# A macaron of expert layers and attention on one core: later downs signalled by bank, part of the last units on other engines, one normalisation spread over the stream

## The chip, the core and the metric

One core of a Trainium2 chip runs the whole program in one launch. TensorE multiplies into PSUM (eight banks of 128 x 512 float32), VectorE and ScalarE read PSUM and write to SBUF, GpSimd computes in SBUF alone, and SyncE issues most of the transfers. The metric is the device time of one execution in microseconds, taken as the median of several runs.

## The reference

The input is 1024 tokens of 256 numbers (4 x 256 x 256). Six layers follow, each added to the tokens: an expert layer of the first kind, a small attention over rows, the first kind again, then an expert layer of the second kind, causal attention with 16 heads, and the second kind again. Each takes the layer norm of the tokens. The second kind, which the change concerns, is this:

```python
gate = xt @ wg                                   # 8 experts
top_val, top_idx = jax.lax.top_k(gate, 4)
gs = jax.nn.softmax(top_val, axis=-1)
gs_eff = jnp.ones_like(gs) + gs - jax.lax.stop_gradient(gs)
h = jax.nn.relu(jnp.einsum('nd,ehd->neh', xt, w1))   # 256 -> 128 per expert
out_all = jnp.einsum('neh,eoh->neo', h, w2)          # 128 -> 256
out_k = jnp.take_along_axis(out_all, top_idx[:, :, None], axis=1)
out = jnp.einsum('nk,nko->no', gs_eff, out_k)        # x = x + 0.5 * out
```

The attention between its two uses has key and value from a 128-wide latent, heads of 16, a linear bias and a softmax over 256 keys.

## The kernel before

Tokens lie in SBUF as eight tiles of 128 x 256 (`x`). They are worked on in two blocks of four tiles (`BT` = 4), block 0 and block 1. To stay near float32, every product is three: each operand is split into a rounded high part and a low rest, and `split3` (lines 792 to 795) issues high by high, high by low and low by high.

Each engine has its own instruction list, written out by hand, and semaphores between them. There is no scheduler: what stands in the code is the order on each engine, and an engine waits at the head of its list.

**The second expert layer** computes all eight experts for all tokens and weighs them. A block is eight units (one per expert), numbered n = 0 to 31 over the program: blocks 0 and 1 before the attention are units 0 to 15, those after it 16 to 31. One unit is: an up product on TensorE (six products of 128 x 512); the ReLU on ScalarE, once as the value and once rounded (`hidden`, lines 1557 and 1558); the low rest on GpSimd (`hidden_lo`, line 697); the down product `down1` on TensorE, four tiles of tokens with three products each into two PSUM banks, two tiles to a bank; and the accumulation `acc1` on VectorE (line 2236), for each of the four tiles one instruction that multiplies PSUM by the expert's weight of each token (`aff`) and adds it to `x`. The down of unit n is issued two units after its up, and waits until the accumulation of unit n - 2, which used the same two banks (4 and 5, or 6 and 7), is done. `down1` signals the semaphore `down1_ready` once, with its last product; `acc1` waits for that, ScalarE and GpSimd wait for it before they overwrite a hidden part. After the last up, the downs of units 30 and 31 are issued (`left_downs`). After the second tile of the last unit VectorE releases the store of two tiles, after the last tile the final one.

**The attention's stream** is a loop over steps s = 0 to 77 (`for s in range(4 * HEADS + SUM)`, on TensorE, ScalarE and VectorE alike), over 64 pairs of sequence and head. In step s TensorE multiplies scores of head s (lines 1231 and 1234), VectorE adds the bias and takes the minima (2319), and seven steps later TensorE multiplies the scores the other way round (`scores_t`, 1263 and 1265), ScalarE takes the exponential (`probs`, 1688, into `pbt`), GpSimd masks it (711). Head h of `scores_t` waits for the exponential of head h - 2. Every four heads TensorE turns the shifts (`shift_turn`, 1246), which ScalarE copies (1681), multiplies probabilities by values (`pv`, 1282), and ScalarE copies the result (`out_t`, 1695); now and then a tile is turned back, normalised and projected (1297, 1304, 793 to 795 with `wa`).

In step 57 VectorE takes the statistics of block 0 for the layer norm of the next expert layer, GpSimd makes the scale and the shift, and in step 61 (`LN_STEPS[1]`) ScalarE writes the four normalised tiles `z` (`normalise`, line 1387), behind the exponential of that step. TensorE transposes them in step 66 (line 808, `Z_STEP`), in step 67 ScalarE rounds the transposes (`zh`, 1394).

Of the kernel before, what the change touches and what calls it, by code (L numbers as in the profile page):

```python
# [17 lines left out]
ALU = mybir.AluOpType  # L18
# [4 lines left out]
D = 256  # L23
TOKENS = 1024
TILES = TOKENS // P
BT = 4
BLK = BT * P
KC = D // P
E = 8
# [42 lines left out]
HALVES = SLOTS // HALF  # L72

# [8 lines left out]
def program(nc, x_in, w0, w1, wr, pre, posts, att0, r0, ident_in, cap_in, iota_in, wa, rows_in, bias_in, split_out, z_rows, y_rows,  # L82
            out,
            stages=STAGES):
    with ExitStack() as ctx:
# [157 lines left out]
        down1_s = sem("down1_ready")  # L243
        lgt_ps_s = sem("logits_t_in_psum")
# [107 lines left out]
        f0, norms = blocks["ffn0"], len(NORMS)  # L352
        routed = {}
# [81 lines left out]

        def first_later(n):

            return f0 and n < U1
# [14 lines left out]
        def down_base(n):  # L453

            if not f0 or n < 2:
                return 6 - 2 * (n % 2)
            return 2 if n == 2 else 4 + 2 * (n % 2)
# [168 lines left out]
        def _(pool):  # L626
# [48 lines left out]
            def hidden_lo(st, b):  # L675
# [5 lines left out]
                for c in range(U1):  # L681
# [13 lines left out]
                    if n >= NA and not (first_later(n) and n >= 6):  # L695
                        pool.wait_ge(down1_s, n - NA + 1)
# [3 lines left out]
                    if st.k + b == 1 and c >= U1 - WL and "attn1" in stages:  # L700
                        i = c - (U1 - WL)
                        cols = slice(i * WA // WL, (i + 1) * WA // WL)
                        if i == 0:
                            pool.wait_ge(wah_s, 1)
                        nc.gpsimd.tensor_tensor(wa_l[:, cols], wa_raw[:, cols], wa_h[:, cols].bitcast(F32),
                                                ALU.subtract).then_inc(wal_s, 1)

# [45 lines left out]
            for st in plan:  # L753
                for b in range(2):
                    if st.kind == "ffn1":
                        if before(st, b) == "ffn0":
                            gather_all(f0 - 1)
                        hidden_lo(st, b)
                    elif st.kind == "ffn0":
# [31 lines left out]
        def _(pe):  # L791
# [315 lines left out]
            def down1(n):  # L1107
                c, (hi, lo) = n % U1, hidden_parts(n)
                pe.wait_ge(al1_s, n + 1)
                if f0 and NA <= n < NA + 2:  # L1110
                    pe.wait_ge(acc_s, E + n - 2)
                elif n >= (NA if f0 else 2):
# [11 lines left out]
                mm.then_inc(down1_s, 1)  # L1124
# [242 lines left out]
        def _(act):  # L1367
# [14 lines left out]
            def normalise(p):  # L1382
# [3 lines left out]
                for t in range(BT):  # L1386
                    a = nc.scalar.activation(z2[:, b, t, :], x[:, BT * b + t, :], ACT.Identity, bias=shift_z[:, t:t + 1],  # L1387
                                             scale=zs[:, t:t + 1])
                a.then_inc(z_s, 1)
# [157 lines left out]
            def hidden(n):  # L1547
# [3 lines left out]
                if n >= NA and not (first_later(n) and n >= 6):  # L1551
                    act.wait_ge(down1_s, n - NA + 1)
# [29 lines left out]

            def ffn1(st):
                p, k = st.p, st.k
                for b in range(2):
# [3 lines left out]
                    for c in range(U1):  # L1589
# [19 lines left out]
                        if fb == 1 and c == 4 and "attn1" in stages:  # L1609
                            act.wait_ge(sel_in_s, 32)  # L1610
                            nc.scalar.activation(pad[K_ROWS:P, :], rows_raw, ACT.Copy).then_inc(rows_s, 1)

# [25 lines left out]
            def attn1(st):  # L1638
# [16 lines left out]
                for s in range(4 * HEADS + SUM):  # L1655
# [8 lines left out]
                    if s == LN_STEPS[1]:  # L1664
                        normalise(p + 2)
# [59 lines left out]
        def _(dve):  # L1725
# [499 lines left out]
            def acc1(n):  # L2225
                fb, e = divmod(n, U1)
                b, base, total = fb % 2, down_base(n), E + n
                dve.wait_ge(down1_s, n + 1)
# [5 lines left out]
                for t in range(BT):  # L2234
                    xt = x[:, BT * b + t, :]
                    i = V.scalar_tensor_tensor(xt, ps[:, base + t // 2, (t % 2) * D:(t % 2 + 1) * D],  # L2236
                                               aff[:, b, t, e:e + 1], xt, ALU.mult, ALU.add)
                    if t == 1 and n == U1 * blocks["ffn1"] - 1:
# [224 lines left out]
```

## Time and profile before

| | |
|---|---|
| three timed runs | 504.17, 506.76, 507.1 us, median 506.76 |
| profiled execution | 502.75 us, span 500.8 us |
| mean granted TensorE clock | 0.991 of full |
| TensorE busy | 459.9 us (92%) |
| VectorE busy | 363.4 us (73%) |
| ScalarE busy | 270.7 us (54%) |
| GpSimd busy | 155.9 us (31%) |

The span runs from the first instruction to the last; the execution's time has a little more around it. PE stands for TensorE, DVE for VectorE, ACT for ScalarE, POOL for GpSimd. In a timeline row the first number is the start in us, the second the length; instructions of one kind that follow each other are one row with their count behind an x; square brackets at the end give the time for which the engine stood idle before the row and what ended that. The granted clock is a share of 2.4 GHz; 0.50 is 1.2 GHz.

### The profile page before, as it was taken

How to read it: one execution, taken by the hardware profiler on the slowest of the kernel's cores; microseconds unless marked ns; L12 is line 12 of the kernel's file. 1: busy time of each engine (PE TensorE's matmuls, PEld its weight loads, DVE VectorE, ACT ScalarE, POOL GpSimd, SP SyncE). 2: the span in 40 equal slices, each digit the busy share in tenths (PEclk: the TensorE clock that was granted, in tenths of full speed). 3: DMA queues.
4: the chain of work that ended last, by engine and by line, in shares of the span. 5: the costliest groups of instructions: out<-in, count | busy, mean ns of one | idle time of the engine just before them, and what ended most of it. 6: DMA issues, size and time to landing. Idle time of an engine off the chain costs nothing. (4 is left out here: it accounts for less than half of the span.)

```text
span 500.8 us, 9620 instructions
## 1 busy us (share of the span) xinstructions
PE 459.9 (92%) x3062; PEld 394.1 (79%) x3062; DVE 363.4 (73%) x1196; ACT 270.7 (54%) x599; POOL 155.9 (31%) x221
## 2 busy tenths in 40 slices
PE   1999999999999999999999887999689998799996
PEld 1788888899888898887988766888568777678885
DVE  4668798768456887367885488898398878359685
ACT  3657643455544855445755486364547666644531
POOL 2001000341007710046410436358014334325352
PEclk9999999999999999999999999999899999899999
DMA  6333350033223342142434312671777220000101
GB/s 204 113 93 95 92 193 1 33 116 99 82 88 103 106 131 81 50 146 80 138 89 136 116 41 96 73 112 27 260 202 247 72 65 1 1 2 2 42 1 42
DMA packets 35328, 45.96 MB, mean 92 GB/s; under 512 B 4401, under 2 KB 27825, under 8 KB 35281
## 3 DMA queue, kind: packets, MB, share of 16 engines
q1 hardware_dynamic: 31920, 38.55, 27.0%
q0 software_dynamic: 2304, 6.29, 4.0%
q10 hardware_dynamic: 1056, 0.52, 0.4%
q8 instruction: 26, 0.43, 0.4%
q14 instruction: 22, 0.17, 0.1%
HBM read 26.47 MB, written 16.25 MB: 85 GB/s over the span
## 5 line engine op out<-in xcount | busy, mean ns | idle before, releaser
L793 PE MATMUL ps<-zh,w0u_h 128*128 128x512 f32 x160 | 65.2, 407 | 1.8 <-ACT zh L1394 1.5
L794 PE MATMUL ps<-zh,w0u_l 128*128 128x512 f32 x160 | 63.4, 396 | 0.0
L795 PE MATMUL ps<-zl,w0u_h 128*128 128x512 f32 x160 | 63.3, 396 | 0.0
L2236 DVE SCALAR_TENSOR_TENSOR x<-ps,aff,x 128x256 f32<-128x256 f32 x128 | 53.0, 476 | 10.0 <-PE ps L795 8.3
L793 PE MATMUL ps<-w0d_h,ah 128*128 128x256 f32 (+1 forms) x205 | 58.1, 284 | 0.4 <-DVE al L1902 0.2
L795 PE MATMUL ps<-w0d_l,ah 128*128 128x256 f32 (+1 forms) x205 | 57.2, 279 | 0.0
L794 PE MATMUL ps<-w0d_h,al 128*128 128x256 f32 (+1 forms) x205 | 57.1, 279 | 0.0
L697 POOL TENSOR_TENSOR al<-act,ah 128x512 fp32r<-128x512 f32 x27 | 35.0, 1295 | 45.5 <-ACT ah L1558 43.9
L2319 DVE CUSTOM_DVE_ANT_0 ps<-ps,bias 128x256 f32<-128x256 f32 (+1 forms) x128 | 42.4, 384 | 7.5 <-PE ps L1234 6.6
L711 POOL TENSOR_SCALAR_AFFINE_SELECT pbt<-pbt 128x256 f32<-128x256 f32 x64 | 25.9, 409 | 59.9 <-ACT pbt L1688 59.5
L1423 ACT ACTIVATE gel<-ps 128x512 f32<-128x512 f32 x40 | 23.9, 598 | 36.1 <-PE ps L795 36.0
L793 PEld LDWEIGHTS ps<-w0d_h,ah 128*128 128x128 f32 x205 | 38.5, 188 | 3.1 <-issue 2.0
L723 POOL DMA_INDIRECT z_rows<-z,slots_u x24 | 25.6, 1066 | 44.9 <-DVE slots_u L1956 38.5
L794 PEld LDWEIGHTS ps<-w0d_h,al 128*128 128x128 f32 x205 | 38.5, 188 | 1.1
L1890 DVE TENSOR_TENSOR act<-gel,ps 128x512 f32<-128x512 f32 x40 | 27.3, 682 | 16.0 <-ACT gel L1423 16.0
L793 PE MATMUL ps<-w_h,ah 128*128 128x256 f32 x120 | 34.5, 287 | 4.7 <-DVE x L2236 3.1
L795 PEld LDWEIGHTS ps<-w0d_l,ah 128*128 128x128 f32 x205 | 38.5, 188 | 0.0
L650 POOL TENSOR_SCALAR zs_e<-mv 128x4 f32<-128x4 f32 x12 | 2.5, 210 | 114.7 <-DVE mv L1774 114.6
L793 PEld LDWEIGHTS ps<-zh,w0u_h 128*128 128x128 f32 x160 | 30.8, 193 | 8.8 <-ACT zh L1394 1.8
L1688 ACT ACTIVATE pbt<-ps 128x384 f32<-128x384 f32 x64 | 30.6, 493 | 11.1 <-PE ps L1265 10.4
L1557 ACT ACTIVATE act<-ps 128x512 f32<-128x512 f32 x32 | 19.0, 594 | 32.3 <-PE ps L795 30.6
L1435 ACT ACTIVATE ah<-act 128x512 fp32r<-128x512 f32 x40 | 25.1, 628 | 20.8 <-DVE act L1890 20.0
(240 smaller groups left out, 1354.9 us busy)
## 6 DMA issues: line engine op xcount, KB each, us to landing
stage<-in_w_dram SPq DMA_DIRECT2D x16, 384.0 KB, 3.1
stage<-z_rows SPq DMA_DIRECT2D x21, 256.0 KB, 2.9
y_rows<-tmp SPq DMA_DIRECT2D x21, 256.0 KB, 2.1
qs<-split_out SPq DMA_DIRECT2D x24, 128.0 KB, 2.6
ks<-split_out SPq DMA_DIRECT2D x48, 64.0 KB, 2.4
stage<-in_w_dram SPq DMA_DIRECT2D x8, 256.0 KB, 3.0
z_rows<-tmp SPq DMA_DIRECT2D x1, 1920.0 KB, 8.3
ks<-pad SPq DMA_DIRECT2D x6, 256.0 KB, 9.3
```

Source lines behind the costliest of these rows:

```text
L697: nc.gpsimd.tensor_tensor(lo, act32[:, n % 2, :], hi.bitcast(F32), ALU.subtract).then_inc(al1_s, 1)
L711: nc.gpsimd.affine_select(both, both, pattern=[[0, 2], [1, P]], compare_op=ALU.is_ge, fill=0.0, base=0, channel_multiplier=-1).then_inc(ca ...
L723: nc.gpsimd.indirect_dma_start(z_rows, bass.IndirectOffsetOnAxis(ap=slots_u[:, fb % 2, t, r:r + 1], axis=0), z2[:, fb % 2, t, :], None).th ...
L793: pe.matmul(o, lh, rh, start=start, stop=False, **kw)
L794: pe.matmul(o, ll, rh, start=False, stop=False, **kw)
L795: return pe.matmul(o, lh, rl, start=False, stop=stop, **kw)
L1423: nc.scalar.activation(gel[:, n % 2, :], ps[:, 2 * (n % 2), :], ACT.Gelu_apprx_tanh).then_inc(gelu_s, 1)
L1435: nc.scalar.activation(dst, src, ACT.Copy).then_inc(ah_s, 1)
L1688: nc.scalar.activation(pbt[:, hd // GROUP % 2, hd % GROUP, :], ps[:, turned_bank(hd), 0:3 * P], ACT.Exp, scale=-1.0).then_inc(exp_s, 1)
L1890: V.tensor_tensor(act32[:, n % 2, :], gel[:, n % 2, :], ps[:, 2 * (n % 2) + 1, :], ALU.mult)\
L2236: i = V.scalar_tensor_tensor(xt, ps[:, base + t // 2, (t % 2) * D:(t % 2 + 1) * D], aff[:, b, t, e:e + 1], xt, ALU.mult, ALU.add)
L2319: i = V.tensor_tensor_reduce(s, s, bias[:, cols], 1.0, FAR, ALU.add, ALU.min, nmin[:, hd // GROUP % 2, c, j:j + 1])
```

## The change

Four edits, in the second expert layer and the attention's stream.

1. `down1` signals twice, with the last product of each bank. `acc1` waits for the first signal ahead of its first tile and for the second ahead of its third. Others that waited for the down wait for twice the count.
2. In units 29 and 30 (the two ahead of the last) the fourth tile is not accumulated by VectorE: after its last hidden part ScalarE multiplies it by the expert's weight from PSUM into `tmp` (`weigh_shared`), and GpSimd adds that to `x` (`add_shared`). VectorE's third tile, in the same bank, waits for ScalarE's read; its fourth tile of unit 31 waits for both adds.
3. The last down (unit 31) writes banks 2 and 3 instead of 6 and 7, and waits for the hidden part that had read bank 2 rather than for the accumulation of unit 29.
4. In the stream, `normalise` writes one tile in each of the steps 61 to 64 instead of four in step 61; the signal goes with the fourth.

```diff
+SHARED = 2
+        def shared(n):
+            return units1 - 1 - SHARED <= n < units1 - 1
@@ down_base
+            if n == units1 - 1:
+                return 2
             return 2 if n == 2 else 4 + 2 * (n % 2)
@@ GpSimd
-                        pool.wait_ge(down1_s, n - NA + 1)
+                        pool.wait_ge(down1_s, 2 * (n - NA + 1))
+            def add_shared(n):
+                i = n - (units1 - 1 - SHARED)
+                pool.wait_ge(weighted_s, i + 1)
+                if i:
+                    pool.wait_ge(share_s, i)
+                else:
+                    pool.wait_ge(acc_s, E + n)
+                xt = x[:, TILES - 1, :]
+                nc.gpsimd.tensor_tensor(xt, xt, tmp[:, n % 2, :], ALU.add).then_inc(share_s, 1)
@@ TensorE, down1
                 if f0 and NA <= n < NA + 2:
                     pe.wait_ge(acc_s, E + n - 2)
+                elif n == units1 - 1:
+                    pe.wait_ge(ah1_s, n - 1)
                 elif n >= (NA if f0 else 2):
                     pe.wait_ge(acc_s, E + n - 1)
...
-                mm.then_inc(down1_s, 1)
+                    if t % 2:
+                        mm.then_inc(down1_s, 1)
@@ ScalarE
-            def normalise(p):
+            def normalise(p, tiles=range(BT)):
...
-                for t in range(BT):
+                for t in tiles:
...
-                a.then_inc(z_s, 1)
+                if BT - 1 in tiles:
+                    a.then_inc(z_s, 1)
...
+            def weigh_shared(n):
+                act.wait_ge(down1_s, 2 * (n + 1))
+                act.wait_ge(tk, TK * (routed["ffn1", n // U1] + 1))
+                nc.scalar.activation(tmp[:, n % 2, :], ps[:, down_base(n) + 1, D:2 * D], ACT.Copy,
+                                     scale=aff[:, n // U1 % 2, BT - 1, n % U1:n % U1 + 1]).then_inc(weighted_s, 1)
...
-                    if s == LN_STEPS[1]:
-                        normalise(p + 2)
+                    if LN_STEPS[1] <= s < LN_STEPS[1] + BT:
+                        normalise(p + 2, (s - LN_STEPS[1],))
@@ VectorE, acc1
-                dve.wait_ge(down1_s, n + 1)
...
                 for t in range(BT):
+                    if t % 2 == 0:
+                        dve.wait_ge(down1_s, 2 * n + t // 2 + 1)
+                    if t == 2 and shared(n):
+                        dve.wait_ge(weighted_s, n - (units1 - 1 - SHARED) + 1)
+                    if t == BT - 1 and shared(n):
+                        continue
+                    if t == BT - 1 and n == units1 - 1:
+                        dve.wait_ge(share_s, SHARED)
```

The order on ScalarE in the stream, around step 61, before. `pbt` is an exponential, `z` a normalised tile, `ah`, `act` and `qs` are copies, `zh` the rounded transposes.

```order
391 L1688 ACTIVATE pbt<-ps 128x384
392 L1681 ACTIVATE qs<-ps 32x512
393 L1688 ACTIVATE pbt<-ps 128x384
394 L1387 ACTIVATE z<-x,shift_z,zs 128x256 x4
395 L1688 ACTIVATE pbt<-ps 128x384
396 L1699 ACTIVATE ah<-ps 128x256
397 L1688 ACTIVATE pbt<-ps 128x384
398 L1695 ACTIVATE act<-ps 128x256
399 L1688 ACTIVATE pbt<-ps 128x384
400 L1681 ACTIVATE qs<-ps 32x512
401 L1688 ACTIVATE pbt<-ps 128x384 x3
```

The same place on ScalarE with the change:

```order
392 L1719 ACTIVATE qs<-ps 32x512
393 L1726 ACTIVATE pbt<-ps 128x384
394 L1414 ACTIVATE z<-x,shift_z,zs 128x256
395 L1726 ACTIVATE pbt<-ps 128x384
396 L1414 ACTIVATE z<-x,shift_z,zs 128x256
397 L1737 ACTIVATE ah<-ps 128x256
398 L1726 ACTIVATE pbt<-ps 128x384
399 L1414 ACTIVATE z<-x,shift_z,zs 128x256
400 L1733 ACTIVATE act<-ps 128x256
401 L1726 ACTIVATE pbt<-ps 128x384
402 L1414 ACTIVATE z<-x,shift_z,zs 128x256
403 L1719 ACTIVATE qs<-ps 32x512
```

Each of the next three exponentials now has one tile ahead of it where the first had four, and the fourth tile stands ahead of the shift copy `qs`.

The order on VectorE at the end of the program, units 30 and 31, before, with the semaphores that a row waits for:

```order
923 L2236 SCALAR_TENSOR_TENSOR x<-ps,aff,x 128x256 [waits moe_accumulated,down1_ready]
924 L2236 SCALAR_TENSOR_TENSOR x<-ps,aff,x 128x256 x3
925 L2236 SCALAR_TENSOR_TENSOR x<-ps,aff,x 128x256 [waits moe_accumulated,down1_ready]
926 L2236 SCALAR_TENSOR_TENSOR x<-ps,aff,x 128x256 x3
927 L2243 MEMSET mark 128x1 [waits moe_accumulated]
```

The end with the change, units 29 to 31:

```order
979 L2281 SCALAR_TENSOR_TENSOR x<-ps,aff,x 128x256 [waits down1_ready,moe_accumulated]
980 L2281 SCALAR_TENSOR_TENSOR x<-ps,aff,x 128x256
981 L2281 SCALAR_TENSOR_TENSOR x<-ps,aff,x 128x256 [waits last_tile_weighted,down1_ready]
982 L2281 SCALAR_TENSOR_TENSOR x<-ps,aff,x 128x256 [waits down1_ready,moe_accumulated]
983 L2281 SCALAR_TENSOR_TENSOR x<-ps,aff,x 128x256
984 L2281 SCALAR_TENSOR_TENSOR x<-ps,aff,x 128x256 [waits last_tile_weighted,down1_ready]
985 L2281 SCALAR_TENSOR_TENSOR x<-ps,aff,x 128x256 [waits down1_ready,moe_accumulated]
986 L2281 SCALAR_TENSOR_TENSOR x<-ps,aff,x 128x256
987 L2281 SCALAR_TENSOR_TENSOR x<-ps,aff,x 128x256 [waits down1_ready]
988 L2281 SCALAR_TENSOR_TENSOR x<-ps,aff,x 128x256 [waits last_tile_shared_added]
989 L2288 MEMSET mark 128x1 [waits moe_accumulated]
```

Twelve instructions of three units are ten; each unit has a wait between its second and third tile, and the last tile one for GpSimd.

## Rows read from the trace of the kernel before

**Rows 1.** Chain of waits, last step (start, us, engine and tile, line).

```profile
496.47 1.66 DVE x L2236 x4
```

**Rows 2.** Timeline of ScalarE around the normalisation, 427 to 436.

```profile
427.26 2.06 ACT L1387 ACTIVATE z<-x,shift_z,zs 128x256 f32<-128x256 f32 x4
429.23 0.47 ACT L1688 ACTIVATE pbt<-ps 128x384 f32<-128x384 f32 x1
...
431.88 0.59 ACT L1681 ACTIVATE qs<-ps 32x512 fp32r<-32x512 f32 x1 [0.88 <-PE ps L1246]
...
433.59 0.49 ACT L1688 ACTIVATE pbt<-ps 128x384 f32<-128x384 f32 x1 [0.60 <-PE ps L1265]
435.96 0.49 ACT L1688 ACTIVATE pbt<-ps 128x384 f32<-128x384 f32 x1 [1.88 <-PE ps L1265]
```

**Rows 3.** Timeline of TensorE in the last third of the stream.

```profile
429.84 0.30 PE L1263 MATMUL ps<-qs,ks 128*128 128x128 f32 x1 [1.64 <-ACT pbt L1688]
...
430.80 1.05 PE L1246 MATMUL ps<-ident,macc 128*128 128x128 f32 x4
...
433.49 1.18 PE L1282 MATMUL ps<-pbt,va 128*32 128x256 f32 x16
434.60 1.10 PE L808 MATMUL ps<-ident,z 128*128 128x128 f32 x8
...
438.63 0.86 PE L1282 MATMUL ps<-pbt,va 128*32 128x256 f32 x16
...
441.69 1.09 PE L1297 MATMUL ps<-ident,act 128*128 128x128 f32 x8 [0.50 <-ACT act L1695]
```

**Rows 4.** Busy time by stretch: PE, PEld, DVE, ACT, POOL, granted clock, DMA share, GB/s.

```profile
300.00:303.00 3.00, 1.43 (x10) 1.13 (x9) 2.32 (x4) 2.60 (x10) 1.72 (x2) 1.00 0.00 0
351.00:354.00 3.00, 0.65 (x3) 0.19 (x1) 1.46 (x3) 2.91 (x6) 0.20 (x1) 1.00 0.89 328
...
428.00:431.00 3.00, 1.18 (x7) 0.84 (x7) 1.40 (x7) 3.00 (x8) 0.82 (x2) 0.96 0.00 0
431.00:434.00 3.00, 3.00 (x20) 2.55 (x23) 0.42 (x1) 1.49 (x3) 0.82 (x2) 0.50 0.00 0
```

**Rows 5.** Timeline of TensorE, the last downs.

```profile
491.92 0.28 PE L795 MATMUL ps<-w_l,ah 128*128 128x256 f32 x1
...
492.63 0.28 PE L795 MATMUL ps<-w_l,ah 128*128 128x256 f32 x1
...
494.75 0.36 PE L793 MATMUL ps<-w_h,ah 128*128 128x256 f32 x1 [0.43 <-DVE x L2236]
```

**Rows 6.** The accumulation's line: ns min/median/max, and its waits (us, times).

```profile
L2236 DVE SCALAR_TENSOR_TENSOR x<-ps,aff,x x128: 451/474/485, 307.7 to 497.7; 128x256 f32<-128x256 f32 x128
its engine sat idle before it (us, times) until:
  PE ps L795: 8.3, 8
```

**Rows 7.** Timelines of VectorE at 341 and TensorE at 362.

```profile
341.14 1.66 DVE L2236 SCALAR_TENSOR_TENSOR x<-ps,aff,x 128x256 f32<-128x256 f32 x4 [1.13 <-PE ps L795]
...
362.43 0.39 PE L1231 MATMUL ps<-ks,qs 96*128 96x256 f32 x1 [1.29 <-DMA ks<-split_out]
```

**Rows 8.** Timeline of VectorE, minima of two heads, a wait between them.

```profile
426.27 0.14 DVE L2319 DVE_READ_ACCUMULATOR2_ANT nmin<- 128x1 f32 x1
426.27 0.46 DVE L2319 CUSTOM_DVE_ANT_0 ps<-ps,bias 128x256 f32<-128x256 f32 x1
```

**Rows 9.** Timeline of VectorE, the last three units.

```profile
492.95 5.18 DVE L2236 SCALAR_TENSOR_TENSOR x<-ps,aff,x 128x256 f32<-128x256 f32 x12 [1.14 <-PE ps L795]
```

**Rows 10.** Groups of ScalarE by form: busy us, mean ns, idle before.

```profile
L1459 ACT ACTIVATE macc<-macc,gate_w 128x256 f32<-128x256 f32 x12 | 5.3, 496 | 0.0
L1695 ACT ACTIVATE act<-ps 128x256 f32<-128x256 f32 x8 | 3.1, 382 | 1.6 <-PE ps L1282 1.6
```

**Rows 11.** Timeline of GpSimd, its last subtraction.

```profile
492.69 1.30 POOL L697 TENSOR_TENSOR al<-act,ah 128x512 fp32r<-128x512 f32 x1 [1.44 <-ACT ah L1558]
```

More of the change, by code:

```diff
@@ L243, in program @@
         down1_s = sem("down1_ready")
+        weighted_s = sem("last_tile_weighted")
+        share_s = sem("last_tile_shared_added")
         lgt_ps_s = sem("logits_t_in_psum")
@@ L352, in program @@
         f0, norms = blocks["ffn0"], len(NORMS)
+        units1 = U1 * blocks["ffn1"]
         routed = {}
@@ L758, in _ @@
                         hidden_lo(st, b)
+                        if st.after is None and b:
+                            for n in range(units1 - 1 - SHARED, units1 - 1):
+                                add_shared(n)
                     elif st.kind == "ffn0":
@@ L1551, in hidden @@
                 if n >= NA and not (first_later(n) and n >= 6):
-                    act.wait_ge(down1_s, n - NA + 1)
+                    act.wait_ge(down1_s, 2 * (n - NA + 1))
                 if n >= 2:
@@ L1611, in ffn1 @@
                             nc.scalar.activation(pad[K_ROWS:P, :], rows_raw, ACT.Copy).then_inc(rows_s, 1)
+                if st.after is None:
+                    for n in range(units1 - 1 - SHARED, units1 - 1):
+                        weigh_shared(n)
             def q_hi(b, m):
@@ L2237, in acc1 @@
                                                aff[:, b, t, e:e + 1], xt, ALU.mult, ALU.add)
-                    if t == 1 and n == U1 * blocks["ffn1"] - 1:
+                    if t == 1 and n == units1 - 1:
                         i.then_inc(x_half_s, 1)
```

## The prediction

> **What bounds the kernel now.** I read the busy shares, then the chain of waits, then the timelines of the two places that the change touches, then the list of what waited for the accumulation. TensorE is busy nearly everywhere; what can be won lies where it stands still or where the end of the program hangs on another engine. The chain of waits shows two such places. The last 5 us of work is VectorE: three accumulations of a unit back to back, the final one from 496.47 [rows 1], after which only the store is left. And in the last third of the attention stream (425 to 442 us) the chain hops between ScalarE and TensorE. There ScalarE does four tiles of the normalisation in one go, from 427.26 to 429.23, ahead of the next exponential [rows 2]; TensorE stands 1.64 us for that exponential (429.84, [rows 3]). TensorE is busy 1.18 of the three microseconds from 428, and in the next three its granted clock is 0.50, the lower of its two rates (1.2 instead of 2.4 GHz) [rows 4]. While TensorE crawls, ScalarE waits for it three times: 0.88, 0.60 and 1.88 us [rows 2]. Then both go on in step to 441.69, where the last heads are turned back [rows 3] and the last block begins; from there on the program runs as one chain, so what the stream gains arrives at the end.
>
> The sum is made against the profiled execution: span 500.8 us, its time 502.75 (1.95 lie around the span). The median of the three timed runs, 506.76, is 4.0 above that.
>
> **Part 1, normalisation by tiles.** Nothing is removed or added but three pairs of waits, long satisfied by then; the four tiles move behind four different exponentials. A tile takes 0.49 us of ScalarE (427.26 to 429.23, a quarter) and an exponential 0.38 (0.47 long, and back to back each starts some 0.09 before its neighbour's end, as 427.26 + 2.06 against 429.23 shows, [rows 2]). Stepped through with the same durations, from 427.26: tile, exponential of head 55 at 427.75 instead of 429.23, tile, turned copy, exponential 56 at 428.88, tile, copy, exponential 57 at 430.02, last tile done 430.9. ScalarE is no further at this point than before (430.99): it did the same work without a gap. TensorE is further. Head 57 is released at 428.35 instead of 429.84, head 58 at 429.5, so the turn of the shifts and the output projection are issued at 429.7 to 431.0 instead of from 430.80 on [rows 3]. Taking the full rate (a choice, see below), head 59 follows at 431.0, the product with V (0.86 long, 0.79 to the next, as at 438.63 [rows 3]) at 431.2, the eight transposes (0.85) at 431.9, head 60 at 432.8. The normalisation's last tile is now ready at 431.0 instead of 429.3; the transposes that read it come at 431.9, so the delay is covered by 0.9 us; if that cover went, TensorE's queue behind the transposes (heads 60 to 63) would wait with them.
> ScalarE, from 430.9: shift copy 0.62, exponentials 58 and 59 to 432.28 without a wait, 0.96 of idle for head 60, which starts at 433.24 instead of 435.96 [rows 2]. The gain is **2.7 us**: 3.36 us of idle become 0.96, and 0.3 come from back-to-back issue. From there on both chains have the same steps, so 441.69 becomes 439.0.
> Bounds: with the clock down at 431 as before, product and transposes take 0.8 us longer (a product with V takes 1.18 there against 0.86, [rows 3]), the gain is 1.9. I take the full rate: of three stretches of three microseconds, the one with TensorE busy 1.43 was followed by 1.00, those with 0.65 and 1.18 by a fall [rows 4], and the new stretch from 428, with some 2.2, lies nearest the first.
> The Trainium skill, page "TensorE: Matmul & The Clock Gate", section "A second HAM failure mode: psum-queue depth-cycling", says that short idles between groups of matmuls, when they come often enough, make the clock swing between its rates. This trace does not bear that out so far: the stretch with 1.43 is made of just such idles and keeps 1.00 [rows 4]. By that rule this edit would trade one long wait for several short ones and could lose; its time is the third rival.
>
> **Part 2, signal by bank.** Each of the 32 downs signals after six and after twelve products instead of after twelve; accumulation's third tile gets a wait. Six products take 0.71 us (491.92 to 492.63, [rows 5]), so an accumulation that waits for its down can start 0.71 earlier. Only 8 of the 32 did wait for TensorE, 8.3 us in all [rows 6]; at the others VectorE was behind and nothing changes. Of the 8, five are followed by more idle or by a read that TensorE or ScalarE sets. One is at 341.14, with the rounding of the next input right behind it: that run of VectorE moves up by 0.5, until it comes to roundings that wait for ScalarE; behind it lie the transfers for which TensorE waits 1.29 us at 362.43 [rows 7]. Between 0 and 0.5; I take 0.1, as the last of those writes hangs on ScalarE. The last two are in part 3.
> Price of the added waits: the head minima have a satisfied wait for TensorE between two instructions of VectorE and start with no gap (426.27, [rows 8]). Nothing, then; the other end is 0.06 us (one instruction lasts 0.474 [rows 6], the distance in a row is 0.415, 1.66 / 4 [rows 7]) on each of some 14 accumulations that lie on the chain: 0.8 lost.
>
> **Part 3, the last three units.** Before: VectorE starts unit 29 at 492.95 and does twelve tiles in 5.18, to 498.13 [rows 9]; the last down waits 0.43 for unit 29 and starts at 494.75 [rows 5].
> After: unit 29's first bank is written at 492.20 (491.92 + 0.28), tiles 0 and 1 run 492.24 to 493.07. ScalarE finished the last hidden part at 492.6 and is free; it weighs tile 3 when the down ends at 492.91. Its cost has no row: 0.38 for a plain copy of that size out of PSUM, 0.50 for a copy with a factor per partition out of SBUF [rows 10]. I take 0.45, between; the end is 493.41. Tile 2 waits for that (I allow 0.08 for the signal): 493.49, and the next unit starts 0.51 later, at 494.0. Unit 30: two tiles to 494.83, its weighing ends 494.81, tile 2 at 494.89. Unit 31 starts at 495.41. Its down no longer waits for unit 29 and follows directly at 494.16, first bank ready 495.0: VectorE, not TensorE, sets the start. Four tiles: 497.07. That is **1.0 us** earlier than 498.13. If weighing cost nothing, TensorE would set 495.05 and the gain would be 1.4; with 0.50, another 0.1 per signal and the 0.06 per wait, 0.6.
> GpSimd's two adds of 128x256 are new too. By half of its 128x512 subtraction (1.30 from 492.69, [rows 11]) they cost 0.65 each, at most 1.30. It is free at 493.99; adds end at 495.6, or 496.7 at most, and the last tile needs them at 496.65. Covered. The store of the first half and the final store keep their distance and move with the accumulation.
>
> **Sum:** 2.7 + 0.1 + 1.0 = 3.8 us. Span 497.0, time of that execution 498.95; from the median, 506.76 - 3.8 = **503.0 us**. That is 0.75%, under the 1% that a measurement of this kernel tells from no change (its three runs lie 2.9 us apart).
>
> **Rivals.**
> 1. Clock drops once all the same: 1.9 + 0.1 + 1.0 = 3.0, 503.8 us. For it: ScalarE still works without a gap from 427 to 432 and paces TensorE; against it, the busy 2.2 of 3. Chance 0.2.
> 2. The tail turns into a wait for ScalarE: if VectorE's third tile starts late by a few tenths per unit, or the added waits cost their upper end, 0.3 to 0.6 stay of part 3 and part 2 costs: total 2.4, 504.4. Chance 0.13.
> 3. Slower: short idles hold TensorE at half rate for the rest of the stream, 428 to 441. Before, TensorE spent 3.8 us from 430.80 to 434.60 [rows 3] on work that takes about 2.1 at full rate, a loss of 1.7. Thirteen microseconds are 3.4 such stretches, 5.8 lost, of which some 1.5 fit into idles of TensorE: 2.7 - 4.3 = -1.6; with 1.1 from the other parts the kernel is 0.5 slower, 507.3. It decides from the point where the granted clock stays at 0.50 for more than about 9 us. Chance 0.06.
> 4. More than forecast: the middle yields 0.5, the weighing is hidden (1.4), the stream 3.0 and a little more: 4.9 to 5.5, 501.5. Chance 0.13.
> 5. It does not do what it says: the tiles land after the exponentials anyway, or the half signals find VectorE always behind. The eight waits [rows 6] speak against it; 506.8. Chance 0.03.
> The forecast has 0.45.
>
> **Range.** The mechanisms reach from 501.3 to 507.3. The median of three has a scatter of its own of about 1.5 either way. I leave out the slower rival and take 500.2 to 505.8. Faster by over 1% needs less than 501.7: the fourth rival and the lower scatter of the forecast, 0.22. Slower by over 1% needs a half-rate stream and bad scatter: 0.05. Within 1%: 0.73.
>
> **What would show it.** Right: in the stream no row of TensorE with more than a microsecond for an exponential, clock 1.00 from 428 to 440, the transposes some 3.6 us after head 57's products rather than 4.8 (429.84 to 434.60, [rows 3]), and the turned-back heads 2.7 earlier. In the tail, VectorE starts each of the last units under a running down, in groups of two, one, two, one, four, and the last down without a wait. Wrong: 0.50 in the clock row near 431; a wait of the transposes for the last tile; VectorE idle over half a microsecond for ScalarE in the last units; more than 0.05 us between second and third tile in units where VectorE is behind; TensorE's wait at 362 gone, or longer.

## The result, and the profile after

The changed kernel takes **502.37 us** (median of 16 runs, 500.39 to 507.42), the kernel before 506.44 in the runs beside it (16 runs, 504.17 to 509.67). The ratio is 0.9928, with a 95% interval of 0.9903 to 0.9954: 3.65 us gained, between 2.3 and 4.9 (the two medians themselves lie 4.07 apart). The forecast was 503.0.

Yet the two profiled executions show no gain: 503.03 us after, 502.75 before. The first lines and the clock row of the page of the changed kernel:

```profile
span 501.1 us, 9631 instructions
...
PE 460.9 (92%) x3062; PEld 395.3 (79%) x3062; DVE 363.0 (72%) x1194; ACT 271.5 (54%) x601; POOL 160.3 (32%) x223
...
PEclk9999999999999999999999999999888999999999
```

A comparison of two spans would end here with "nothing". Divided into stretches by marks that both traces have, they tell what was gained and what was lost again:

| stretch (from, to) | before | after | difference |
|---|---|---|---|
| start to the first accumulation of the second expert stage | 307.73 | 310.54 | +2.81 |
| to VectorE's second mark (a memset behind the accumulations of the stage's second block) | 39.66 | 38.87 | -0.79 |
| to the first scores of the stream (TensorE, waiting for DMA) | 15.04 | 14.21 | -0.83 |
| to the shift copy of the stream's step 61 (ScalarE) | 63.83 | 66.42 | +2.59 |
| to the last heads, turned back (TensorE) | 15.43 | 12.91 | -2.52 |
| to the end of the last accumulation (VectorE) | 56.44 | 55.34 | -1.10 |
| to the end of the span | 2.7 | 2.8 | +0.1 |
| sum | 500.8 | 501.1 | +0.3 |

The first row lies ahead of everything the change touches: in the 14 traces taken for this study it runs from 307.7 to 314.2, and the trace of before is the shortest of them. The fourth row is TensorE's clock. TensorE's busy time by stretch in the changed kernel (columns as in [rows 4]):

```profile
370.00:373.00 3.00, 1.85 (x11) 1.45 (x12) 2.93 (x17) 1.16 (x3) 0.83 (x2) 1.00 0.65 182
373.00:376.00 3.00, 2.78 (x13) 2.52 (x14) 2.79 (x18) 1.55 (x4) 0.79 (x2) 0.53 0.66 179
376.00:379.00 3.00, 3.00 (x15) 2.78 (x14) 1.75 (x12) 1.61 (x4) 0.82 (x2) 0.50 1.01 382
...
427.00:430.00 3.00, 2.14 (x17) 1.70 (x16) 2.90 (x20) 1.13 (x3) 2.06 (x6) 1.00 0.00 0
430.00:433.00 3.00, 2.45 (x28) 1.58 (x26) 2.90 (x17) 2.93 (x7) 1.46 (x4) 1.00 0.02 5
433.00:436.00 3.00, 2.70 (x31) 2.23 (x32) 0.65 (x2) 2.95 (x8) 0.83 (x3) 1.00 0.00 0
```

Early in the stream the granted clock is 0.50 for some seven microseconds; before, 373 to 379 had 1.00. Around the normalisation it is now 1.00 throughout, where it was 0.50 in [rows 4]. There the change does what it says. ScalarE, timeline of that place:

```profile
430.04 0.59 ACT L1719 ACTIVATE qs<-ps 32x512 fp32r<-32x512 f32 x1 [1.91 <-PE ps L1273]
...
431.04 0.59 ACT L1414 ACTIVATE z<-x,shift_z,zs 128x256 f32<-128x256 f32 x1
431.54 0.48 ACT L1726 ACTIVATE pbt<-ps 128x384 f32<-128x384 f32 x1
431.91 0.59 ACT L1414 ACTIVATE z<-x,shift_z,zs 128x256 f32<-128x256 f32 x1
433.03 0.61 ACT L1414 ACTIVATE z<-x,shift_z,zs 128x256 f32<-128x256 f32 x1
434.16 0.62 ACT L1414 ACTIVATE z<-x,shift_z,zs 128x256 f32<-128x256 f32 x1
...
437.23 0.49 ACT L1726 ACTIVATE pbt<-ps 128x384 f32<-128x384 f32 x1 [0.93 <-PE ps L1292]
```

One tile, one exponential, four times; the three waits of [rows 2] have become one of 0.93. The same shift copy in the kernel before, from which the stretch of 15.43 in the table runs:

```profile
426.26 0.59 ACT L1681 ACTIVATE qs<-ps 32x512 fp32r<-32x512 f32 x1 [1.90 <-PE ps L1246]
```

TensorE, the same place with the change:

```profile
432.16 0.30 PE L1290 MATMUL ps<-qs,ks 128*128 128x128 f32 x1 [0.17 <-ACT pbt L1726]
433.30 0.30 PE L1290 MATMUL ps<-qs,ks 128*128 128x128 f32 x1 [0.67 <-ACT pbt L1726]
...
435.87 1.09 PE L832 MATMUL ps<-ident,z 128*128 128x128 f32 x8
...
442.95 1.09 PE L1324 MATMUL ps<-ident,act 128*128 128x128 f32 x8 [0.51 <-ACT act L1733]
```

Heads 57 and 58 waited 1.64 [rows 3] and 0.18 us for their exponentials; now it is 0.17 and 0.67. The end, VectorE:

```profile
490.71 1.66 DVE L2281 SCALAR_TENSOR_TENSOR x<-ps,aff,x 128x256 f32<-128x256 f32 x4 [1.13 <-PE ps L819]
493.49 0.88 DVE L2281 SCALAR_TENSOR_TENSOR x<-ps,aff,x 128x256 f32<-128x256 f32 x2 [1.11 <-PE ps L819]
494.70 3.59 DVE L2281 SCALAR_TENSOR_TENSOR x<-ps,aff,x 128x256 f32<-128x256 f32 x8 [0.34 <-ACT tmp L1615]
498.36 0.06 DVE L2288 MEMSET mark<- 128x1 f32 x1
```

Two tiles of unit 29, a wait of 0.34 for ScalarE's weighing, then eight tiles without a gap: its third, three of unit 30 (the wait there is already satisfied), four of unit 31. ScalarE and GpSimd at the end:

```profile
494.12 0.48 ACT L1615 ACTIVATE tmp<-ps,aff 128x256 f32<-128x256 f32 x1 [0.33 <-PE ps L819]
495.54 0.48 ACT L1615 ACTIVATE tmp<-ps,aff 128x256 f32<-128x256 f32 x1 [0.94 <-PE ps L819]
```

```profile
495.13 0.74 POOL L727 TENSOR_TENSOR x<-x,tmp 128x256 f32<-128x256 f32 x1
496.09 0.74 POOL L727 TENSOR_TENSOR x<-x,tmp 128x256 f32<-128x256 f32 x1 [0.22 <-ACT tmp L1615]
```

A weighing takes 0.48 us, an add 0.74. The last add ends at 496.83, about a microsecond before the last tile, which starts some 0.47 before 498.29, needs it. The list of the accumulation's waits, which answers to [rows 6]:

```profile
L2281 DVE SCALAR_TENSOR_TENSOR x<-ps,aff,x x126: 452/476/485, 310.5 to 497.8; 128x256 f32<-128x256 f32 x126
its engine sat idle before it (us, times) until:
  PE ps L819: 6.0, 6
  ACT tmp L1615: 0.3, 1
```

Eight waits for TensorE of 8.3 us in all have become six of 6.0.

### The profile page after: what moved, and what is told of

Its sections match the earlier page's. It is cut to its first block and busy times, and to the rows that moved or that the text cites. A ratio compares the mean times of both kernels' runs of the same rounds, so it can differ in the third digit from the quotient of the medians.

```text
span 501.1 us, 9631 instructions
## 1 busy us (share of the span) xinstructions
PE 460.9 (92%) x3062; PEld 395.3 (79%) x3062; DVE 363.0 (72%) x1194; ACT 271.5 (54%) x601; POOL 160.3 (32%) x223
```

## The experiments

A single time says little here, since the runs of one kernel lie several us apart; what separates the theories is the length of a stretch in each profiled execution. Four are used, all between rows that every kernel has. **S**: the shift copy of step 61 to the turned-back heads. **M**: the first accumulation to the second mark. **T**: the turned-back heads to the end of the last accumulation. **D**: the first scores to that shift copy, the early stream. "Clock 0.50 in S" says whether the granted clock fell there in that execution.

| kernel | S | clock 0.50 in S | M | T | D | time, us | ratio to before |
|---|---|---|---|---|---|---|---|
| before | 15.43 | yes | 39.66 | 56.44 | 63.83 | 506.4 | |
| tiles alone | 12.91 | no | 39.69 | 56.41 | 63.82 | 503.87 | 0.994 [0.9915, 0.9966] |
| all but tiles | 13.86 | no | 38.85 | 55.34 | 67.70 | 504.62 | 0.9966 [0.994, 0.9993] |
| before, filled | 13.89 | no | 39.67 | 56.42 | 63.94 | 504.13 | 0.9967 [0.9939, 0.9995] |
| bank signal alone | 15.23 | yes | 38.81 | 55.52 | 63.94 | 505.0 | one run |
| before, waits swapped | 13.86 | no | 39.42 | 56.42 | 63.83 | 505.44 | 0.9987 [0.9959, 1.0015] |
| change, old banks | 12.92 | no | 38.87 | 55.25 | 66.25 | 503.19 | one run |
| change, no sharing | 12.91 | no | 38.87 | 55.52 | 63.82 | 500.51 | one run |
| change | 12.91 | no | 38.87 | 55.34 | 66.42 | 502.37 | 0.9928 [0.9903, 0.9954] |
| change again | 12.91 | no | 38.87 | 55.26 | 65.78 | 502.56 | 0.9933 [0.9905, 0.9962] |
| four tiles on VectorE | 12.43 | no | 38.92 | 55.21 | 65.15 | 502.13 | 0.989 [0.9864, 0.9916] |
| again | 12.44 | no | 38.91 | 55.21 | 66.84 | 501.79 | 0.9923 [0.9896, 0.995] |
| two tiles on VectorE | 12.42 | no | 38.94 | 55.35 | 65.37 | 501.94 | 0.9918 [0.9888, 0.9947] |
| again | 12.42 | no | 38.85 | 55.26 | 64.04 | 501.8 | 0.9929 [0.9899, 0.9959] |

**Tiles alone.** The kernel before with one edit:

```diff
-                    if s == LN_STEPS[1]:
-                        normalise(p + 2)
+                    if LN_STEPS[1] <= s < LN_STEPS[1] + BT:
+                        normalise(p + 2, (s - LN_STEPS[1],))
```

> The kernel before with the normalisation spread over four steps, and nothing else. From the first normalised tile on ScalarE to the turning back of the last heads on TensorE the kernel before takes 14.43 us (427.26 to 441.69) and the changed one 11.91 (431.04 to 442.95). My theory: this edit alone makes it 11.9, with the granted clock at 1.00 through that stretch; from there to the last accumulation it stays at 56.4 as before; time 2.5 us less, ratio 0.995. Rival: the stream's gain needs something of the other edits, or was an accident of the clock in one profile: the stretch stays near 14.4 and the ratio near 1.000.

The shift copy on ScalarE, then head 57, head 58 and the turned-back heads on TensorE in that kernel:

```profile
428.61 0.59 ACT L1682 ACTIVATE qs<-ps 32x512 fp32r<-32x512 f32 x1 [1.91 <-PE ps L1246]
```

```profile
430.73 0.30 PE L1263 MATMUL ps<-qs,ks 128*128 128x128 f32 x1 [0.18 <-ACT pbt L1689]
431.87 0.30 PE L1263 MATMUL ps<-qs,ks 128*128 128x128 f32 x1 [0.67 <-ACT pbt L1689]
...
441.52 1.09 PE L1297 MATMUL ps<-ident,act 128*128 128x128 f32 x8 [0.50 <-ACT act L1696]
```

S is 12.91 as in the whole change, the clock stays at 1.00, M and T are those of before. The ratio gives 3.0 us (1.7 to 4.3). So the stream's part is this edit's alone.

**All but tiles.** The changed kernel with the four lines above turned round:

> The kernel before with the edits to the downs (signal by bank, two last tiles shared, last down in other banks), but the normalisation in one step. My theory: the stream's stretch stays at 14.4 us with the clock at 0.50 for some 3 us in it, the stretch from the turned-back heads to the last accumulation goes from 56.44 to 55.3; time 1.1 us less, ratio 0.998, hard to tell from no change by the times. Rival: signals by bank also bring something ahead of the stream (the middle, 341 to 362), then the ratio is 0.996 or less and TensorE's wait of 1.29 us for the stacks is gone.

T and M fall as in the whole change. But S is 13.86, not 15.43. TensorE waits just as long for the exponential as in [rows 3], and no fall follows. One row of TensorE's timeline:

```profile
439.38 0.30 PE L1290 MATMUL ps<-qs,ks 128*128 128x128 f32 x1 [1.64 <-ACT pbt L1725]
```

And its stretches:

```profile
437.00:440.00 3.00, 1.21 (x11) 0.84 (x7) 1.94 (x11) 3.00 (x8) 0.84 (x3) 1.00 0.00 0
440.00:443.00 3.00, 2.97 (x34) 2.50 (x35) 0.42 (x1) 2.01 (x5) 1.56 (x4) 1.00 0.00 0
```

TensorE is busy 1.21 of three microseconds, practically the 1.18 that was followed by 0.50 in [rows 4] (at the same distance from the shift copy both have 1.18), and here 1.00 follows. The forecast's argument from busy shares falls with this pair. It also splits the gain in S: 0.95 (13.86 to 12.91) is order alone, 1.57 (15.43 to 13.86) is the clock; by the trace of the bank signal alone, further down, the clock's part is 1.37 (15.23 to 13.86).

**Before, filled.** To hold TensorE busy through its wait, the kernel before gets seven products ahead of head 57, which nothing reads:

```diff
+                if hd == FILL:
+                    for i in range(FILLS):
+                        pe.matmul(ps[:, 2, :], wa_h[:, W_Q:W_Q + P], wa_h[:, W_Q:W_Q + 2 * D], start=True, stop=True)
```

> The kernel before, normalisation in one step, with seven products of 128x512 whose result nobody reads put on TensorE ahead of head 57, where it stands 1.64 us for ScalarE. Order and waits of everything else are as before. It tells what of the stream's gain is TensorE's clock and what is the order. My theory: the clock stays at 1.00, and the stretch of 14.43 us becomes about 12.6, since at full rate the transposes end about 433.7 and the exponential of head 60 starts about 434.15 instead of 435.96; the remaining 0.7 of the gain is order. Rival, clock alone: it becomes 11.9 as in the changed kernel. Rival, order alone: it stays above 14.

The stretches of that kernel:

```profile
428.00:431.00 3.00, 3.00 (x29) 2.16 (x18) 1.97 (x12) 3.00 (x8) 0.66 (x2) 1.00 0.00 0
431.00:434.00 3.00, 2.76 (x32) 2.12 (x31) 0.82 (x2) 2.44 (x6) 1.38 (x5) 1.00 0.00 0
```

Clock 1.00, S 13.89: with the filler the kernel before has the S of the executions in which the clock did not fall, and it gains 0.33% (0.05 to 0.61) by it, 1.7 us. Its S has none of the order's 0.95, so this is the clock's part alone. Beside 1.57 for one fall that speaks for a fall in most timed runs of before, but the interval is wide, and since the clock also stayed up without a filler (the kernels with S of 13.86), this one trace alone does not prove the filler to be the cause.

The mean granted clock that is on record for each timed run says more. In a span of 501 us a stretch of 3.4 us at 0.50 takes 0.0034 off that mean. The profiled execution of before has 8.6 us at 0.50 (355.7 to 359.1, 430.8 to 434.2, and from 499.1 to the end, behind TensorE's last product) and a mean of 0.991. The kernel before ran 70 times beside the experiments: 47 runs have 0.991 or 0.992, 20 have 0.989 or less, three have more. Of tiles alone 11 of 12 have 0.997, of this kernel 8 of 10 have 0.996. That is 5 to 6 us less at 0.50: the 3.4 in S and, by the traces of the two, the stretch behind the last product (none and 0.3 us, where before has 1.8). The mean does not tell the place, but both edits concern that place alone. So, as an estimate, nearly every run of before falls there. The traces of all but tiles and of the waits swapped, without the fall, look like exceptions: none of the 22 timed runs of those two kernels has more than 0.994.

**Bank signal alone.** The tiles in one step, no shared tiles, old banks:

```diff
-SHARED = 2
+SHARED = 0
...
-            if n == units1 - 1:
-                return 2
...
-                elif n == units1 - 1:
-                    pe.wait_ge(ah1_s, n - 1)
```

> The kernel before with the signal by bank alone: no shared tiles, last down in the old banks with the old wait. My theory: from the turned-back heads to the last accumulation 56.44 becomes 55.75, as the last three accumulations start 0.7 earlier and then run back to back; the last down's wait of 0.43 us for VectorE is gone, because unit 29 is done earlier. Rival: without the other banks the last down still waits and the stretch stays above 56.1.

T is 55.52, 0.92 less than before: most of the tail's 1.1 needs neither ScalarE nor GpSimd. The last row of VectorE's accumulation in that kernel:

```profile
495.31 5.05 DVE L2274 SCALAR_TENSOR_TENSOR x<-ps,aff,x 128x256 f32<-128x256 f32 x12 [1.12 <-PE ps L817]
```

Twelve tiles of three units in 5.05 us against 5.18 in [rows 9], so 0.13 is not the earlier start. The other 0.79 is the start: some 0.7 by six products. The last down has no wait for VectorE any more, in its old banks. And the clock fell again, with the wait of 1.64 ahead:

```profile
432.00:435.00 3.00, 1.81 (x7) 1.59 (x8) 0.77 (x3) 2.39 (x7) 1.22 (x3) 0.72 0.00 0
435.00:438.00 3.00, 3.00 (x29) 2.50 (x28) 0.42 (x1) 1.57 (x3) 0.79 (x2) 0.71 0.00 0
```

**Before, waits swapped.** Whence the 0.13? The change puts the wait for VectorE's own last accumulation first and the wait for the down behind it. The kernel before, with that alone:

```diff
-                dve.wait_ge(down1_s, n + 1)
                 if e == 0:
...
                 if total:
                     dve.wait_ge(acc_s, total)
+                dve.wait_ge(down1_s, n + 1)
```

> The kernel before with one swap: the accumulation waits for the accumulation ahead of it first and for its down second, instead of the other way round. In the kernels with signals by bank a run of twelve accumulated tiles takes 5.05 us on VectorE where the kernel before takes 5.18, so each joint between two units is some 0.065 shorter, which nobody forecast. Theory: the order of the two waits does that; then twelve tiles take 5.05 here too, with the signal after twelve products, and the stretch from the turned-back heads to the last accumulation falls from 56.44 to about 56.2. Rival: it comes from the waits between the second and third tile, or from the earlier signal; then twelve tiles take 5.18 as before.

VectorE in the kernel before:

```profile
307.73 6.92 DVE L2236 SCALAR_TENSOR_TENSOR x<-ps,aff,x 128x256 f32<-128x256 f32 x16
315.75 3.41 DVE L2236 SCALAR_TENSOR_TENSOR x<-ps,aff,x 128x256 f32<-128x256 f32 x8
```

and in that one:

```profile
312.16 6.71 DVE L2236 SCALAR_TENSOR_TENSOR x<-ps,aff,x 128x256 f32<-128x256 f32 x16
319.99 3.35 DVE L2236 SCALAR_TENSOR_TENSOR x<-ps,aff,x 128x256 f32<-128x256 f32 x8
...
495.71 3.36 DVE L2236 SCALAR_TENSOR_TENSOR x<-ps,aff,x 128x256 f32<-128x256 f32 x8 [1.14 <-PE ps L795]
499.23 1.66 DVE L2236 SCALAR_TENSOR_TENSOR x<-ps,aff,x 128x256 f32<-128x256 f32 x4 [0.16 <-PE ps L795]
```

Sixteen tiles take 6.71 us where the kernel before has 6.92, eight take 3.35 where it has 3.41 (and 3.42 at 329.30). That is 0.07 for each joint, a place where one unit follows another: 3 joints in the first run, 1 in the second. M is 39.42, 0.24 less. T does not move (56.42): the last down waits for unit 29 as before, and now VectorE waits 0.16 for TensorE in return. So the order of two waits is worth 0.07 a joint, and only where VectorE is the bound. The timed runs do not tell this kernel from before (0.9959 to 1.0015).

**Change, old banks.** The last down in the old banks, with its old wait (the second and third pieces of the diff of the bank signal alone):

> The changed kernel with the last down in its old banks and with its old wait for the accumulation of unit 29. The signal by bank alone brought the stretch from the turned-back heads to the last accumulation from 56.44 to 55.52, all edits 55.34. Theory: other banks for the last down bring nothing, since unit 29 is accumulated by the time TensorE gets there: 55.34 to 55.4, and no wait of TensorE for VectorE at the last down. Rival: the wait comes back and it is above 55.5.

```profile
493.63 0.88 DVE L2277 SCALAR_TENSOR_TENSOR x<-ps,aff,x 128x256 f32<-128x256 f32 x2 [1.11 <-PE ps L817]
494.84 3.58 DVE L2277 SCALAR_TENSOR_TENSOR x<-ps,aff,x 128x256 f32<-128x256 f32 x8 [0.34 <-ACT tmp L1611]
```

VectorE's row is that of the changed kernel, T is 55.25. The other banks bring nothing.

**Change, no sharing.** `SHARED = 0`, and without the wait of the last tile for GpSimd:

> The changed kernel without shared tiles: VectorE accumulates all four tiles of units 29 and 30; signal by bank and other banks for the last down stay. Signal by bank alone gave 55.52 us from the turned-back heads to the last accumulation, all edits 55.34. Theory: 55.5, so sharing is worth 0.2 us and the other banks nothing. Rival: without sharing, the other banks free the last down and it is 55.3 too, then sharing is worth nothing.

VectorE, the last three units:

```profile
490.83 5.05 DVE L2279 SCALAR_TENSOR_TENSOR x<-ps,aff,x 128x256 f32<-128x256 f32 x12 [1.11 <-PE ps L819]
```

T is 55.52, the same as by the bank signal alone, against 55.25 to 55.34 with shared tiles. The two weighings, two adds and two semaphores are worth about 0.2 us: two tiles less are 0.83 (at 1.66 / 4 each, [rows 7]), of which the wait takes 0.34, and the ten tiles that are left take 0.88 + 3.59 = 4.47 instead of 5.05 - 0.83 = 4.22.

**Four, and two, tiles on VectorE.** In the changed kernel ScalarE still works without a gap from 430 to 436. VectorE has little to do after the last minima. One version takes all tiles from ScalarE, the other the last two, and puts the first ahead of the shift copy, where ScalarE waits for TensorE anyway:

```diff
-                    if LN_STEPS[1] <= s < LN_STEPS[1] + BT:
-                        normalise(p + 2, (s - LN_STEPS[1],))
...
+                    if s == 4 * HEADS - 1:
+                        normalise(p + 2)
```

```diff
-                    if LN_STEPS[1] <= s < LN_STEPS[1] + BT:
-                        normalise(p + 2, (s - LN_STEPS[1],))
+                    if s == LN_STEPS[1]:
+                        normalise(p + 2, (0,))
...
+                    if s == LN_STEPS[1] + 1:
+                        normalise(p + 2, (1,))
...
+                    if s == 4 * HEADS - 1:
+                        normalise(p + 2, (2, 3))
```

> The changed kernel with the four normalised tiles of the stream on VectorE, behind the minima of the last head, and none on ScalarE. VectorE's tile takes 0.41 us elsewhere (four are 1.6) and VectorE is idle there from about 433. From the shift copy of step 61 to the turned-back heads the kernel before takes 15.43 us and the changed one 12.91. Theory: ScalarE is what paces that stretch, so it loses most of what 1.97 us of tiles cost it until TensorE's own work is the bound: about 12.1; time 0.8 less than the changed kernel, ratio to before 0.991. Rival: the transposes now wait for VectorE's last tile (after 434.9 in the changed kernel's clock, where they would be due at 435.1) or TensorE is the bound anyway: 12.9 or more, ratio 0.993.

> The changed kernel with the first normalised tile ahead of the shift copy of step 61, where ScalarE idles 1.9 us, the second behind the next exponential, and the last two on VectorE behind the minima of the last head. Theory as in the run with four on VectorE, but without its late last tile: from the shift copy to the turned-back heads 12.91 becomes 12.0 to 12.3, ratio to before 0.991. Rival: TensorE is the bound: 12.9.

The tiles on VectorE, four in one go in the first version:

```profile
436.38 1.50 DVE L1824 TENSOR_SCALAR z<-x,mv,zs 128x256 f32<-128x256 f32 x4
```

TensorE in it; the transposes have no wait, as with the change:

```profile
438.50 1.09 PE L832 MATMUL ps<-ident,z 128*128 128x128 f32 x8
...
445.59 1.09 PE L1324 MATMUL ps<-ident,act 128*128 128x128 f32 x8 [0.50 <-ACT act L1731]
```

Both end S at 12.42 to 12.44, 0.5 under the change, where 12.1 and 12.0 to 12.3 were expected. That TensorE now bounds the place is not shown: in both it still waits for ScalarE in it, in the first 0.44, 0.62 and 0.50 us. And in the version with two tiles the 0.5 is not all gain: in its second trace the shift copy follows the tile ahead of it at 427.87 without a wait, and D is 64.04, 0.2 longer than in the change without sharing. D and S together are 76.46 against 76.73 there (neither trace has a fall in them), so 0.3 is left. Both were run again beside the changed kernel:

> The changed kernel once more, beside the two with tiles on VectorE. What the stretches of the traces give for it against the kernel before: order in the stream 0.96 us, the clock 1.55 in those runs in which the kernel before falls to half rate there (two traces of four with the tiles in one step), the middle 0.8, the tail 1.1; on average 3.6 us, ratio 0.993. If the clock's part came in every run the ratio would be 0.991, if in none 0.994. In the trace: from the shift copy of step 61 to the turned-back heads 12.9 us, clock 1.00 there.

> Four tiles on VectorE, again, timed on the same chip as the changed kernel. Shift copy to turned-back heads was 12.43 against 12.91, so 0.5 us less than the changed kernel: ratio to before 0.992. Rival: the ratio of 0.989 of its first runs is real and something outside that stretch gains another 1.5 us; then it shows again.

> Two tiles on ScalarE, two on VectorE, again, timed on the same chip as the changed kernel: stretch 12.4, ratio to before 0.992, level with the run with four on VectorE; TensorE sets both (its own products without a gap from head 58 to the transposes).

Beside each other the medians are 502.56, 501.79 and 501.8. All beat the kernel before; the intervals of 0.9905 to 0.9962, 0.9896 to 0.995 and 0.9899 to 0.9959 overlap, so what S shows is seen in the traces and not told apart in the times.

## Why the prediction was right, and where it was not

The time came out as said (503.0 against 502.37), faster by less than 1%. The terms did not all.

- **Part 1, size.** Forecast 2.7 against a trace with the clock down; S measured 2.52 (15.43 to 12.91). The steps were right: no wait over a microsecond for an exponential, transposes 3.71 us after head 57's products (432.16 to 435.87, forecast 3.6), ScalarE's last wait 0.93 (forecast 0.96), clock 1.00.
- **Part 1, reason.** It was taken to be worth 2.7 against every run of before. It is 0.95 always and 1.37 to 1.57 more where the clock falls there. Of four traces with the tiles in one step and no filler, two lost it and two did not; by the estimate from the mean clocks of the timed runs the kernel before loses it nearly always, so that the forecast, made from one trace, had the usual case. Its reason fails all the same. The step "the one with TensorE busy 1.43 was followed by 1.00, those with 0.65 and 1.18 by a fall" does not decide it: 1.21 was followed by 1.00, and 1.85, in the early stream of the changed kernel, by 0.53. Nor is the stretch with 1.43 "made of just such idles": its idle time is one wait of 1.57 us for ScalarE (302.22 in TensorE's timeline of before). What does decide is open; that the clock stayed up with spread tiles was forecast rightly, by an argument that did not carry it.
- **Part 2.** That VectorE "moves up by 0.5" was near; "Between 0 and 0.5; I take 0.1" for what arrives was the mis-sized step. M is 0.79 shorter: 0.24 by the order of the waits, which the forecast did not see, and 0.55 by the signals. From the first accumulation to the first scores the kernels with the old signals take 54.70, 54.66 and 54.01 (54.62 with the waits swapped, so of the 0.24 alone nothing is seen there), the ten traces with the new ones 53.08 to 54.70, mean 53.78: about 0.7 arrives on average, from few traces that scatter by more than that. In the changed kernel's own trace TensorE's wait for the transfer is 0.29, where [rows 7] have 1.29; by itself that shows little, since the nine other traces with the new signals have 0.46 to 3.10 and the four with the old ones 0.61 to 1.41:

```profile
363.62 0.39 PE L1258 MATMUL ps<-ks,qs 96*128 96x256 f32 x1 [0.29 <-DMA ks<-split_out]
```

- **The price of the added waits**, bounded at 0.8: none to be seen. Sixteen tiles in a row take 6.72 us with the wait ahead of each third tile, against 6.71 without it by the waits swapped. VectorE, the changed kernel:

```profile
310.54 6.72 DVE L2281 SCALAR_TENSOR_TENSOR x<-ps,aff,x 128x256 f32<-128x256 f32 x16
```

- **Part 3.** Forecast 1.0, measured 1.10, the last down without a wait as said. The groups came out as two and eight with one wait between, not as two, one, two, one and four. And 0.92 of the 1.10 is the signal by bank with the shorter joints, 0.2 the sharing. The weighing was put at 0.45 and took 0.48, and VectorE's next tile starts 0.10 behind it (494.60 to 494.70), where 0.08 was allowed; the add was put at 0.65 and took 0.74, and stayed covered. The other banks brought nothing, as "VectorE, not TensorE, sets the start" said.
- **What the forecast had not.** The early stream. D is 63.8 to 64.0 us in the seven traces whose clock stays up in it, and 65.2 to 67.7 in the other seven, all of them with the signal by bank: seven of ten, against none of the four with the old signals. In two of the seven the stretch at 0.50 is the one that most traces have just ahead of the stream, come later; in five there is more than that. It costs 1.3 to 3.9 us in such an execution. Whether it is the change's doing, by shifting the transfers and so TensorE's pauses, no run took apart, and the mean clocks of the timed runs speak against it: of 28 runs of the change 10 have 0.989 or less, where 17 have 0.995 or more, and of 70 runs of before 20 have 0.989 or less. That is 36 against 29%, and the mean does not tell the place. It stays open.

Put together: 0.95, 1.57, 0.7 and 1.1 are 4.3 for a run of before with the fall, and 2.8 for one without. Measured are 2.3 to 4.9, which does not tell the two apart. Runs with the usual clock on both sides come nearer to the first: the 43 runs of before at 0.991 have a mean of 506.07 us, the 14 of the change at 0.995 one of 501.72, 4.35 less; among those run beside each other the last time it is 3.7. The forecast's 3.8 lies near both, and in part by luck: part 1 came out 0.2 smaller and the middle 0.6 larger, and the fall that part 1 counts on was taken from one trace, with a reason that does not hold.

Of the rivals, the first and the third needed a fall of the clock with spread tiles. In none of the nine traces that have the tiles spread or on VectorE does the clock fall in S. The rule of the Trainium skill weighed in the forecast (page "TensorE: Matmul & The Clock Gate", section "A second HAM failure mode: psum-queue depth-cycling"), that short idles between groups make the clock swing, did not show there: TensorE's waits of 0.17 and 0.67 us kept 1.00. In the early stream, where the changed kernel's TensorE waits 0.84, 0.86 and 0.67 us for minima (366.03, 370.48, 372.30) and then falls at 373, the trace agrees with it; but tiles alone has 0.40, 0.64 and 0.67 at that point without a fall, and the change run again has 0.41, 0.64 and 0.68 with one. The second rival, a wait for ScalarE in the tail, is there and costs 0.34 once.

## What to carry to other kernels

Before a stall is priced with the clock it seems to cost, look whether other executions of the same program lose the clock there: here 0.95 us were sure and 1.57 hung on a fall that two of four traces had, and the mean granted clock of many timed runs said how usual it is. When spans scatter by more than the gain, measure each edit between two rows that every trace has. A signal after half of the producer's work was worth more than moving work to idle engines, where four instructions brought 0.2 us.

## What the runs showed of the hardware that was not expected

- On VectorE, two waits ahead of an instruction cost 0.07 us more when the wait for TensorE stands before the one for VectorE's own last result than the other way round (6.92 against 6.71 us for 16 tiles with 3 joints, 3.41 against 3.35 for 8 with one). Why, no run shows.
- The stretches at granted clock 0.50 are only in part tied to a place in the program. In 11 of 14 traces one begins 6.6 to 8.9 us ahead of the stream's first scores (355.7 in the trace of before); in the other three it comes later. Others come and go: with the same code ahead of them, traces have them at 296 to 303 (waits swapped), 298 to 302 (all but tiles) or not at all there, and of two executions of one kernel one has them at 364 to 367 and 374 to 381, the other at 369 to 373 (four tiles on VectorE). They last some 3.5 or some 7 us, and one of the longer kind cost the early stream 2.6 us (66.42 against 63.82). That goes some way to explain why runs of one kernel lie five us apart.
